# Keys transposed by DMA in a fused attention and state-space kernel, with their low halves subtracted on GpSimd

**Trace summary.** The page is one execution under the profiler, slowest core; times in us unless marked ns, Lnnn a source line. Parts: engine busy times, 40 slices in busy tenths (PEclk is TensorE's granted clock), DMA queues, the critical chain, the costliest instruction groups (busy, mean ns, idle before and its releaser), DMA issues.

```text
span 1119.2 us, 27578 instructions
## 1 busy us (share of the span) xinstructions
PE 1077.0 (96%) x10435; PEld 913.8 (82%) x10435; DVE 959.2 (86%) x2546; ACT 779.7 (70%) x1772; POOL 278.1 (25%) x328
## 2 busy tenths in 40 slices
PE   4886999999999999999999999999999999999997
PEld 1664888888888888888888888888888888888897
DVE  8879898898988989898898989889898888988763
ACT  5783958768595876859677594867759587685653
POOL 2240313214031231404123140412403132140200
PEclk9896999999999999999999999999999999999999
DMA  7010000000000000000000000000000000000000
GB/s 210 7 39 10 2 11 7 1 16 1 11 7 11 6 1 11 6 11 6 1 16 2 11 7 11 6 1 16 2 11 6 11 7 6 6 6 1 7 2 10
DMA packets 18722, 14.60 MB, mean 13 GB/s; under 512 B 2408, under 2 KB 16160, under 8 KB 18592
## 3 DMA queue, kind: packets, MB, share of 16 engines
q1 hardware_dynamic: 17680, 12.76, 3.9%
q10 hardware_dynamic: 912, 0.09, 0.1%
HBM read 10.75 MB, written 2.10 MB: 11 GB/s over the span
## 4 chain that ended last, share of the span: by engine, by line
PE 90%; DVE 4%; issue 3%; ACT 2%; POOL 1%; SPq 0%; DMA 0%; POOLq 0%; DVEq 0%; ACTq 0%
PE O L565 19%; PE O L468 14%; PE S L484 5%; PE U L547 5%; PE U L548 5%; PE U L549 5%; PE J L382 5%; PE S L449 4%; PE J L343 4%; PE U L449 4%; PE S L404 4%; PE J L345 3%; PE J L344 3%; PE S L400 3%; PE O L475 2%
## 5 line engine op out<-in xcount | busy, mean ns | idle before, releaser
L777 ACT ACTIVATE hid<-U,b1c 128x256 f32<-128x256 f32 x512 | 200.9, 475 | 174.2 <-PE U L549 174.0
L565 PE MATMUL O<-w2s,hid 128*128 128x128 f32 x2048 | 251.0, 276 | 0.0
L565 PEld LDWEIGHTS O<-w2s,hid 128*128 128x128 f32 x2048 | 238.6, 192 | 2.9
L928 POOL TENSOR_SCALAR_AFFINE_SELECT P<-P 128x512 f32<-128x512 f32 x128 | 85.2, 666 | 618.4 <-ACT P L750 618.3
L468 PEld LDWEIGHTS O<-Vx,P 128*128 128x128 f32 x1536 | 188.0, 191 | 30.2 <-issue 10.4
L468 PE MATMUL O<-Vx,P 128*128 128x66 f32 x1536 | 188.6, 273 | 3.7 <-POOL P L928 2.0
L1198 DVE TENSOR_TENSOR_SCAN st<-aexp,u 128x256 f32<-128x256 f32 x256 | 178.1, 696 | 1.1 <-ACT aexp L762 0.9
L920 POOL TENSOR_TENSOR raw<-raw,nr 128x512 f32<-128x512 f32 x124 | 132.4, 1095 | 135.4 <-DVE nr L1066 135.4
L1208 DVE SCALAR_TENSOR_TENSOR y<-st,bc,y 128x256 f32<-128x256 f32 x240 | 133.2, 555 | 8.6
L547 PE MATMUL U<-h2h,w1h 128*128 128x256 f16 x480 | 130.8, 273 | 0.0
L548 PE MATMUL U<-h2l,w1h 128*128 128x256 f16 x480 | 130.8, 273 | 0.0
(11 more groups left out here) (204 smaller groups left out, 2053.9 us busy)
## 6 DMA issues: line engine op xcount, KB each, us to landing
xin<-in_L_attn_x SPq DMA_DIRECT2D x16, 128.0 KB, 2.1
xres<-in_L_attn_x SPq DMA_DIRECT2D x16, 128.0 KB, 2.4
hid<-in_L_ffn_w SPq DMA_DIRECT2D x2, 1024.0 KB, 6.6
out_dram<-fin SPq DMA_DIRECT2D x16, 128.0 KB, 1.8
raw<-in_L_ffn_Wq SPq DMA_DIRECT2D x1, 512.0 KB, 4.6
raw<-in_L_ffn_Wk SPq DMA_DIRECT2D x1, 512.0 KB, 5.9
raw<-in_L_ffn_Wv SPq DMA_DIRECT2D x1, 512.0 KB, 6.8
wos<-in_L_ffn_Wo SPq DMA_DIRECT2D x1, 512.0 KB, 11.0
```

The costliest lines, as they stand in the source:

```text
L565: last = mm(O[e % 2][:, t * P:(t + 1) * P], hid[:, e % 2, m, t * P:(t + 1) * P], w2s[:, e * FC + m, :], start=(m == 0), stop=(m == FC - 1))
L777: fn(hid[:, e % 2, f % FC, :], U[q % 2][:, m * SEQ:(m + 1) * SEQ], ACT.Gelu_apprx_tanh, bias=b1c[:, f:f + 1], scale=1.0 / WS).then_inc(gel ...
```

**Old kernel.**

| what | us |
|---|---|
| time, median of 3 runs (range) | 1120.94 (1120.79 to 1124.52) |
| the profiled execution: time, span | 1120.9, 1119.2 |
| busy: TensorE / VectorE / ScalarE / GpSimd | 1077.0 / 959.2 / 779.7 / 278.1 |
| one body, from dt of one sequence (570.03) to that of the next (636.24) | 66.2 |
| in the stretch 600 to 610, of 10 us: TensorE / VectorE / ScalarE / GpSimd busy | 10.00 / 8.39 / 6.59 / 5.19 |
| a GpSimd multiplication of 128x512 f32, mean | 1.095 |
| a high half of keys on ScalarE, 128x512, mean (560 to 630) | 0.608 |
| a low half of keys on VectorE, 128x512, mean (560 to 630) | 0.680 |

**Computes.**

```python
h = layernorm(xn, ln_g, ln_b)
q, k, v = h @ Wq, h @ Wk, h @ Wv                    # 16 heads of 64
q, k = l2norm(q) * q_scale, l2norm(k) * k_scale
attn = softmax(where(causal, q @ k.T * 10.0, -1e9))
out = (attn @ v) @ Wo
h = layernorm(out, ln_g, ln_b)
gate = softmax(h @ gate_w + gate_b)
hid = gelu(einsum('bsd,edf->bsef', h, w1) + b1)      # 8 experts, 512 wide
moe = einsum('bse,bsed->bsd', gate, einsum('bsef,efd->bsed', hid, w2) + b2)
ffn = layernorm(moe, ln_g, ln_b)
# the other branch, per sequence and channel, 16 states:
s = exp(dt * A) * s + dt * conv(xn) * b;  y = sum(c * s)
result = x + y + ffn
```

**Patch.** From sequence 1 on, TensorE transposes queries alone, into J[0] and J[1] in turn. ScalarE writes the high half of the normalised keys untransposed (Kh, from `raw`), and GpSimd subtracts it from `raw` for the low half (Kl). SyncE issues 16 transposing DMAs of 128x128 f16 for the high halves and 16 for the low ones, with one semaphore for each pair of heads; the load of an input comes between the two. TensorE waits for the pair's semaphore ahead of its scores. On ScalarE the high halves of keys come ahead of decay 14, after decay 15 and, both of the second half, after the experts of m = 1. Sequence 0 keeps the old way.

```diff
...
@@ -112,6 +113,8 @@
         QTl = sb("QTl", [P, NP, SEQ], F16)
         KTh = sb("KTh", [P, NP, SEQ], F16)
         KTl = sb("KTl", [P, NP, SEQ], F16)
+        Kh = sb("Kh", [P, T, HD], F16)
+        Kl = sb("Kl", [P, T, HD], F16)
         Vx = sb("Vx", [P, T, H, VW])
         mxn = sb("mxn", [P, T, 2, P])
@@ -251,6 +259,18 @@
         def y_bank(s):
             return S2[:, 1, 0:SEQ] if s == LAST else O[0][:, 0:SEQ]
+
+        def turned(s, n):
+
+            return n + 1 if s == 0 else NL + (s - 1) * (NP // 2) + n // 2 + 1
+
+        def keys(s, quarter):
+
+            return (s - 1) * (NP // 2) + quarter + 1
+
+        def turn_bank(s, n):
+
+            return J[n % 2] if s == 0 else J[n // 2 % 2]
         def step_bank(s):
             return U[1][:, 0:SEQ] if s == 0 else J[1][:, 0:SEQ]
@@ -276,6 +296,20 @@
             def store_out(s):
                 sp.wait_ge(e_vec, (s + 1) * KE)
                 sp.dma_start(tiles(out[s]), fin[:, :, :]).then_inc(fin_free, 16)
+
+            def turn_keys(s, quarter, low):
+
+                if quarter == 0 and not low:
+                    sp.wait_ge(st_ready, s * NP)
+                if low:
+                    sp.wait_ge(k_lo, keys(s, quarter))
+                else:
+                    sp.wait_ge(k_hi, (s - 1) * (NP // 2) + quarter + 1)
+                src, dst, done = ((Kl, KTl, kt_low) if low else (Kh, KTh, kt_high))
+                for p in (2 * quarter, 2 * quarter + 1):
+                    for t in range(T):
+                        sp.dma_start_transpose(dst[:, p, t * P:(t + 1) * P], src[:, t, p * P:(p + 1) * P]
+                                               ).then_inc(done[p], 16)
             def load_w1(half):
                 if half == 1:
@@ -304,14 +338,21 @@
                 load_w1(0)
             def body(i, older, old, new, newer):
-                if newer:
-                    load_x(i + 2)
+                if not old:
+                    load_x(2)
                 if not old:
                     load_w1(1)
                 if old:
                     load_xres(i)
                 if older:
                     store_out(i - 2)
+                if new:
+                    for quarter in range(NP // 2):
+                        turn_keys(i + 1, quarter, False)
+                    if newer and i + 3 <= LAST:
+                        load_x(i + 3)
+                    for quarter in range(NP // 2):
+                        turn_keys(i + 1, quarter, True)
             def tail():
                 store_out(LAST - 1)
@@ -369,9 +410,11 @@
                 quarter, kind = divmod(n, 2)
                 half = quarter // 2
-                pe.wait_ge(unit, s * NJ + half * 4 + kind * 2 + 2)
-                if n < 2 and s > 0:
-                    pe.wait_ge(v_done, s * 2 * T + 3 + n)
+                pe.wait_ge(unit, s * NJ + half * 4 + (4 if s > 0 and half == 1 else kind * 2 + 2))
+                if s > 0 and n < 4:
+                    pe.wait_ge(v_done, s * 2 * T + 3 + n // 2)
+                elif s > 0:
+                    pe.wait_ge(t_lo, turned(s, n - 4))
                 elif n < 2:
                     pe.wait_ge(qk_raw, NJ - 1 + n)
                 else:
@@ -379,13 +422,17 @@
                 for a in range(2):
                     c0 = ((2 * quarter + a) % 4) * P
                     for t in range(T):
-                        last = tr(J[n % 2][:, (a * T + t) * P:(a * T + t + 1) * P],
+                        last = tr(turn_bank(s, n)[:, (a * T + t) * P:(a * T + t + 1) * P],
                                   raw[:, chunk(t, kind, half), c0:c0 + P], ident[:, :])
                 last.then_inc(t_ready, 1)
             def scores_for_max(s, p):
-                pe.wait_ge(t_hi, s * NL + 2 * (p // 2) + 2)
+                if s == 0:
+                    pe.wait_ge(t_hi, 2 * (p // 2) + 2)
+                else:
+                    pe.wait_ge(t_hi, turned(s, 2 * (p // 2)))
+                    pe.wait_ge(kt_high[p], s * KT)
                 if p == 0:
                     from_one(pe, ex_done, s * NP)
                     from_one(pe, wo_copied, s)
@@ -413,7 +460,7 @@
                     elif s < LAST:
                         pe.wait_ge(g_vec, (s + 1) * KG + 12)
                     else:
-                        pe.wait_ge(t_lo, (s + 1) * NL - 1)
+                        pe.wait_ge(t_lo, turned(s, 4))
                 else:
                     pe.wait_ge(tanh_done, s + 1)
                 for t in range(T):
@@ -432,6 +479,8 @@
                     pe.wait_ge(v_done, 2 * T)
                 else:
                     pe.wait_ge(ex_done, s * NP + p - 1)
+                if s > 0:
+                    pe.wait_ge(kt_low[p], s * KT)
                 if p == 4 and s > 0:
                     pe.wait_ge(o_vec, (s - 1) * KO + 8)
                 if p == 6 and s > 0:
@@ -637,7 +686,6 @@
                 for m in range(NE + 2):
                     if new and m in TURN_AT:
                         turn_qk(i + 1, TURN_AT[m])
-                        turn_qk(i + 1, TURN_AT[m] + 1)
                     if m == 0:
                         output(i)
                     if old and m == 1:
@@ -696,6 +744,8 @@
             def copy_raw(s, j):
                 act.wait_ge(qk_ready, s * NJ + j + 1)
+                if s >= 2 and j % 2 == 1:
+                    act.wait_ge(k_lo, keys(s - 1, NP // 2 - 1))
                 fn(raw[:, j, :], J[j % 2][:, :], ACT.Copy)
                 from_one(act, qk_sum, s * NJ + j - 1)
                 fn(sq[:, j % 2, :], J[j % 2][:, :], ACT.Square).then_inc(qk_raw, 1)
@@ -716,13 +766,22 @@
             def high(s, n):
                 quarter, kind = divmod(n, 2)
-                act.wait_ge(t_ready, s * NL + n + 1)
                 p = 2 * quarter
                 if kind == 0:
-                    fn(QTh[:, p, :], J[n % 2][:, 0:SEQ], ACT.Copy, scale=wcol[:, p:p + 1])
-                    fn(QTh[:, p + 1, :], J[n % 2][:, SEQ:2 * SEQ], ACT.Copy, scale=wcol[:, p + 1:p + 2]
+                    act.wait_ge(t_ready, turned(s, n))
+                    bank = turn_bank(s, n)
+                    fn(QTh[:, p, :], bank[:, 0:SEQ], ACT.Copy, scale=wcol[:, p:p + 1])
+                    fn(QTh[:, p + 1, :], bank[:, SEQ:2 * SEQ], ACT.Copy, scale=wcol[:, p + 1:p + 2]
                        ).then_inc(t_hi, 1)
-                else:
+                elif s > 0:
+                    half, c0 = quarter // 2, quarter % 2 * 2 * P
+                    act.wait_ge(unit, s * NJ + half * 4 + (2 if half == 1 else 4))
+                    from_one(act, kt_high[p], (s - 1) * KT)
+                    from_one(act, kt_high[p + 1], (s - 1) * KT)
+                    fn(Kh[:, :, p * P:(p + 2) * P], raw[:, 4 * half + 1:4 * half + 4:2, c0:c0 + 2 * P], ACT.Copy
+                       ).then_inc(k_hi, 1)
+                else:
+                    act.wait_ge(t_ready, turned(s, n))
                     fn(KTh[:, p:p + 2, :].rearrange("p a q -> p (a q)"), J[n % 2][:, :], ACT.Copy).then_inc(t_hi, 1)
             def copy_max(s, g):
@@ -857,15 +916,18 @@
                     gate_exps(i - 1)
                 if new:
                     copy_v(i + 1, 2)
+                if new:
+                    high(i + 1, 1)
                 decay(i, 14)
-                decay(i, 15)
                 if new:
                     copy_v(i + 1, 3)
                 copy_ot(i, NP - 1)
                 if new:
                     norm_qk(i + 1, 1)
                     high(i + 1, 0)
-                    high(i + 1, 1)
+                decay(i, 15)
+                if new:
+                    high(i + 1, 3)
                 with_gelu_and_tanh()
                 for m in range(NE + 2):
                     if not old and m == 1:
@@ -880,9 +942,11 @@
                         with_gelu_and_tanh()
                     if new and m > 0 and m in TURN_AT:
                         high(i + 1, TURN_AT[m])
-                        high(i + 1, TURN_AT[m] + 1)
                     if old and 1 <= m < NE:
                         gelus(i - 1, m)
+                    if new and m == 1:
+                        high(i + 1, 5)
+                        high(i + 1, 7)
                     if new and m == 8:
                         step_tanh(i + 1)
                 if new:
@@ -920,6 +984,17 @@
                 nc.gpsimd.tensor_tensor(
                     group, group, nr[:, j * 8:(j + 1) * 8].unsqueeze(2).broadcast_to([P, 8, DH]),
                     ALU.mult).then_inc(unit, 1)
+
+            def keys_low(s, quarter):
+
+                p = 2 * quarter
+                half, c0 = quarter // 2, quarter % 2 * 2 * P
+                pool.wait_ge(k_hi, keys(s, quarter))
+                from_one(pool, kt_low[p], (s - 1) * KT)
+                from_one(pool, kt_low[p + 1], (s - 1) * KT)
+                nc.gpsimd.tensor_tensor(
+                    Kl[:, :, p * P:(p + 2) * P], raw[:, 4 * half + 1:4 * half + 4:2, c0:c0 + 2 * P],
```

(23 more changed lines are left out.)

**Estimate beforehand.** TensorE was taken to bound the kernel: 1.74 us a body removed, some 0.9 us returned as a wait, about 0.8 us kept, 12 us in fifteen bodies, giving 1108 us, range 1090 to 1138 us.

**Effect.** Run time stayed within half a per cent, down by 0.49%.

The changed kernel took 1115.75 us (median of five runs, 1114.88 to 1116.01) against 1120.79 us (1119.40 to 1124.52), a ratio of 0.9951 with a 95% interval of 0.9937 to 0.9964: 5.0 us, 0.5%. TensorE lost 20.4 us of busy time (1077.0 to 1056.6), VectorE 17.1 us (959.2 to 942.1); about a quarter of the former reached the end.

What follows compares the result with a forecast made beforehand.

Steps and rivals of the forecast that it cites:

- What TensorE is rid of: Feed-forward half of a body: four key halves of 0.435 us no longer turned, 1.74 us per body, 26 us in fifteen.
- Which wait takes part of it back: At the first scores for the maxima, TensorE waits some 0.9 us for the output projection's copy by ScalarE.
- how late that copy makes the first scores for the maxima: Projection's copy ends near 603.8, before at 603.38; scores stood at 603.73; about 0.8 us per body stays.
- The queue: 32 transposing DMAs per body keep up, with an estimated 1.6 us for each, before the scores want them.
- The way to 1210 us: Each transposition occupies the queue for a 2.0 us landing: 64 us, body some 72 us; slower had chance 0.31.
- VectorE and GpSimd: Feed-forward half: VectorE loses four subtractions and doesn't take over; GpSimd, 25% busy, can take four operations of about 1.1 us.

**Why the prediction was right in its direction and its waits, and wrong in size.**

The forecast was 1108 us, from 12 us saved. The kernel took 1115.75 us against 1120.79 us, 5.0 us saved.

- **What TensorE is rid of: right.** Each body transposes keys in four halves of 0.435 us, 1.74 us in all. With them gone, a step of the feed-forward half that held one takes 4.13 us where it took 4.57 us.
- **Which wait takes part of it back: right.** ScalarE has no idle time between its last copies of V and its copy of the output projection, which TensorE needs before its first scores for the row maxima, and a second copy of keys lengthens that chain. TensorE now waits 0.87 us for that copy in fourteen bodies (forecast 0.9 us). This is the main cause of the small gain, and it was shown by moving one copy of keys behind the projection's, alone: the wait fell to 0.34 us and the time to 1109.13 us, 6.6 us less.
- **The term that was mis-sized: how late that copy makes the first scores for the maxima.** The sum had them at 603.8 us in the times of the trace before, where they stood at 603.73, so 0.07 us late, and 0.8 us a body stayed. They start 0.41 us later than they did, counted from the first transpositions (6.05 us against 5.64 us), and 0.46 us a body stays. Two pieces were off. The chain to the projection's copy became 0.55 us longer (8.85 to 9.40 us), not 0.42 us (603.38 to 603.8): 0.12 us by the end of the copy of the last head pair, where a copy of keys stands among those of V in place of a decay, and 0.43 us behind it. The forecast gave its 603.8 without the terms, so which of them was short isn't known. And 0.14 us pass from the end of the projection's copy to the scores' start (599.30 to 599.44), which the sum set to nothing: it took a slack of 0.35 us (603.38 to 603.73), where 0.14 us was there (9.13 us from the first copy of V to the scores, 594.53 to 603.66, less 8.85 us to the copy's end, less those 0.14 us). So 0.55 - 0.14 = 0.41 us came through, not 0.42 - 0.35 = 0.07 us. At 0.34 us a body, fifteen bodies make 5.1 of the 7 us that were missed.
- **The clock at the ends of the kernel: not in the sum.** In the last body of the profiled execution TensorE's granted clock was 0.50 from 1046 to 1052 us, its 1.2 GHz level, after the engine had been idle 1.1 of 6 us; the stretch behind the last dt took 88.7 us in place of 85.9. Of the four experiments' kernels, which have the same last body, two were profiled with this drop and two without it. The first dt came 1.5 us earlier; there the granted clock was 0.88 from 25 to 30 us, where it was 0.61 before, and with the subtraction left out it was 0.60 and the first dt stood where it had. The five timed runs of the changed kernel had mean clocks of 0.982 to 0.985. The kernel before, in fifteen runs beside the experiments, had 0.982 to 0.990, and took 1120.84 to 1121.64 us at 0.985, against 1114.88 us of the changed kernel, and 1122.35 us at 0.982, against 1115.75 to 1116.01 us. So at equal clocks, by these few runs, the change saves some 6 to 7 us, about the 6.6 us of fifteen bodies. The medians differ by 5.0 us, probably since the runs of the kernel before include some at a higher clock; the clocks of its five runs that were timed with the changed kernel are not known. Whether the change makes the lower clock more frequent stays open.
- **The queue: right, with little room.** The sum allowed 1.6 us a transposition. By the forecast's own figures that holds for the low halves; the high ones had more, two in each 4.4 us. They went out every 1.3 to 1.4 us and landed 2.4 us after issue, overlapped; no row of the waits has TensorE waiting for one. The last low one of a body landed at about 644.4 us (620.17 + 21.84 + 2.4), and TensorE began the last block of scores that reads low halves at 647.4. The way to 1210 us, each holding the queue for its whole landing time, did not happen.
- **VectorE and GpSimd: right that it costs nothing here, for a reason that was not argued.** The forecast had GpSimd's subtractions at about 1.1 us each and nothing of what they do to VectorE. They take 1.35 us (median), and two products of the scan beside them take 1.20 us in place of 0.48 us. With the subtraction cut to two columns they took 0.48 us there. The Trainium skill has the rule, in "SBUF — State Buffer", section "Who interferes with whom": a VectorE instruction with two inputs in SBUF contends with a GpSimd instruction that reads SBUF. The trace agrees, the product having two such inputs. The kernel before shows it too, a product at 1.08 us beside GpSimd's multiplications. With the subtraction left out of the changed kernel the time stayed (1114.28 us, overlapping intervals). It mattered once ScalarE's chain was shorter. With one copy of keys moved behind the projection's copy the kernel took 1109.13 us; with a decay moved into ScalarE's idle time as well it took 1108.84 us, no gain; with both and without the subtraction 1099.23 us. A body went from 64.98 to 64.54 us by the last step.

**What to carry to other kernels.**

Work taken from the busiest engine is worth, at each place, no more than the slack of the next engine there: put the distance from the last common event to the wait beside the slack, semaphore and all, and count late arrivals upstream as well. Here ScalarE had 0.14 us of slack where TensorE became 0.87 us quicker, and the copy of keys that was put into its chain (0.52 us) cost more than the half of transpositions it served (0.435 us). An edit that brings nothing may still be right: look whether another engine took the wait over, and take both away at once before the edit is dropped. And before a difference of a few us between medians is given to an edit, put the runs' clocks beside each other.

**What the runs showed of the hardware.**

- A transposing DMA of 128x128 f16 from SBUF to SBUF holds the issuing queue for a median of 1.23 us (1.09 to 2.50) and lands 2.4 us after issue (2.2 to 4.4). That is 32 KB in 1.23 us, 27 GB/s on this queue; plain loads of 128 KB held it for 0.37 to 0.88 us in the same body and landed in 2.1 to 2.3 us. "Advanced Engine Details and Errata" of the Trainium skill, section "X-Bar Transpose (TRN2)", has transposing DMAs as fast as regular ones. Here, in tiles this small, they are not: they hold the queue longer for a quarter of the bytes, and the measurement decides.
- GpSimd's subtraction of 128x512 (f32 minus f16, to f16) takes 1.35 us in the median, its multiplication of 128x512 f32 1.04 us.
- Beside the subtraction a VectorE product of 128x256 f32 with both inputs in SBUF takes 1.20 us in place of 0.48 us.
- ScalarE's f16 copy of 128x512 takes 0.63 us from SBUF and 0.60 us from PSUM.
